# The causal mask of a Mamba-2 scan: a triangular select on GpSimd in place of a product on TensorE

### What does this kernel compute?

```python
dA = dtc * A
cum = jnp.cumsum(dA, axis=2)
seg = cum[:, :, :, None, :] - cum[:, :, None, :, :]
tri = jnp.tril(jnp.ones((CHUNK, CHUNK), dtype=bool))
decay = jnp.where(tri[None, None, :, :, None], jnp.exp(seg), 0.0)
scores = jnp.einsum('bcin,bcjn->bcij', Cc, Bc)
att = scores[..., None] * decay * dtc[:, :, None, :, :]
y_intra = jnp.einsum('bcijh,bcjhp->bcihp', att, xc)
```

### Which lines change?

The constant matrix and the second matmul into each exponent bank are left out. The exponential is then taken of the whole square, and after the product with the scores GpSimd selects the triangle of `att` in place: 128 partitions by 512 elements, zero where the key is later than the query. A new semaphore orders the product and the select; `att_done` moves to the select. Three small tiles and two copies of the setup go as well.

```diff
@@ log_decays (TensorE)
                     nc.tensor.matmul(banks[b][:, :], tile_row[:, t], sums[:, :, :].rearrange("k h i -> k (h i)"),
-                                     start=True, stop=False)
-                    nc.tensor.matmul(banks[b][:, :], ident_r[:, :], never_r[:, :].unsqueeze(1).broadcast_to((P, HEADS, P)),
-                                     start=False, stop=True).then_inc(bank.filled_sem[b], 1)
+                                     start=True, stop=True).then_inc(bank.filled_sem[b], 1)
@@ attend (GpSimd)
                 pool.tensor_tensor(att[:, t % 2], decay[:, t], scm[:, t % 2].unsqueeze(1).broadcast_to((P, HEADS, P)),
-                                   ALU.mult).then_inc(att_done.sem, 1)
+                                   ALU.mult).then_inc(product_done.sem, 1)
+                pool.wait_ge(*product_done.at(at, t))
+                pool.sem_inc(waited, 1)
+                pool.affine_select(out=att[:, t % 2], in_=att[:, t % 2], compare_op=ALU.is_ge, fill=0.0, base=0,
+                                   pattern=[[0, HEADS], [1, P]], channel_multiplier=-1).then_inc(att_done.sem, 1)
                 pool.wait_ge(*carry_done.at(at, t // 2))
```

More of the change, by code:

```diff
@@ L162, in build @@
         upto = sb("upto", [P, P])
-        never = sb("never", [P, P])
         ones = sb("ones", [P, P])
-        ident_r = sb("ident_r", [P, P], F32R)
-        never_r = sb("never_r", [P, P], F32R)
         LOW = 32
@@ L466, in build @@
         xq_done = signal("xq_done", 1)
+        product_done = signal("product_done", TILES)
         att_done = signal("att_done", TILES)
@@ L1045, in _ @@
         def _(pool):
-            for s in (rstd1_done, rstd2_done, xv_done, xq_done, att_done, ce_done,
+            for s in (rstd1_done, rstd2_done, xv_done, xq_done, product_done, att_done, ce_done,
                       kept_done, hq_done, hv_done, rg_done, g_done, gpair_done, gsum_done):
@@ L1055, in _ @@
             pool.memset(upto[:, :], 1.0)
-            pool.memset(never[:, :], 0.0)
             pool.memset(sel, 0.0)
@@ L1063, in _ @@
                                pattern=[[1, P]], channel_multiplier=-1).then_inc(consts_done, 1)
-            pool.affine_select(out=never[:, :], in_=never[:, :], compare_op=ALU.is_ge, fill=NEVER, base=0,
-                               pattern=[[1, P]], channel_multiplier=-1).then_inc(consts_done, 1)
             pool.affine_select(out=sel, in_=sel, compare_op=ALU.not_equal, fill=1.0, base=0,
                                pattern=[[-1, TILES], [0, P]], channel_multiplier=1).then_inc(consts_done, 1)
-            pool.wait_ge(consts_done, 5)
+            pool.wait_ge(consts_done, 4)
             pool.affine_select(out=sel, in_=sel, compare_op=ALU.not_equal, fill=1.0, base=-LOW,
@@ L1325, in _ @@
             link(dve.tensor_tensor(dtb4[:, :], dtb4[:, :], bias[0:HEADS, MT - 1:MT], ALU.add))
-            dve.wait_ge(consts_done, 6)
+            dve.wait_ge(consts_done, 5)
             link(dve.tensor_scalar(diag4[:, :], ident[0:HEADS, 0:HEADS], dtb4[:, 0:1], None, ALU.mult))
@@ L1330, in _ @@
             link(dve.memset(own_cols[:, :, :, :].bitcast(F32), 0.0))
-            link(dve.tensor_copy(never_r[:, :], never[:, :]))
-            link(dve.tensor_copy(ident_r[:, :], ident[:, :]))
             link(dve.memset(tile_row[:, :, :].bitcast(F32), 0.0))
```

### What did one profiled run look like?

How to read it: one execution, slowest core, us unless ns; L and a number is a source line. 1 busy time by engine, 2 the same in 40 slices (tenths; PEclk the granted TensorE clock), 3 DMA queues, 4 the chain that set the end, 5 groups by cost and what they waited for, 6 DMA issues and landing times.

```text
span 2447.0 us, 45022 instructions
## 1 busy us (share of the span) xinstructions
PE 2311.4 (94%) x14146; PEld 1958.1 (80%) x14146; DVE 2018.7 (82%) x3782; ACT 1416.3 (58%) x2932; POOL 1349.8 (55%) x1284
## 2 busy tenths in 40 slices
PE   0599999999999999999999999999999999999998
PEld 0478888888888888888888888888888888888887
DVE  7778888988888988888887888888888898888884
ACT  0465666565666556656656656646656656566653
POOL 2065555665555566455566555556555566555555
PEclk9999999999999999999999999999999999999999
DMA  2000000000000000000000000000000000000000
GB/s 81 13 1 23 24 23 22 8 22 21 23 24 23 6 24 18 24 23 24 5 23 20 23 24 23 15 14 18 24 23 24 15 13 24 18 24 23 23 5 18
DMA packets 44453, 50.17 MB, mean 21 GB/s; under 512 B 3820, under 2 KB 39408, under 8 KB 44144
## 3 DMA queue, kind: packets, MB, share of 16 engines
q1 hardware_dynamic: 42104, 45.82, 6.2%
q10 hardware_dynamic: 2040, 0.54, 0.1%
HBM read 21.19 MB, written 16.78 MB: 16 GB/s over the span
## 4 chain that ended last, share of the span: by engine, by line
PE 73%; DVE 11%; issue 5%; DMA 3%; ACT 2%; POOL 1%; DVEq 1%; ACTq 0%; SPq 0%; POOLq 0%
PE bank L613 14%; PE bank L628 12%; PE bank L736 11%; PE bank L745 7%; DVE xcs L1429 6%; PE bank L714 5%; PE bank L709 3%; PE bank L701 3%; PE bank L600 2%; PE bank L726 2%; PE bank L684 2%; PE bank L690 2%; DMA u_in<-in_L_attn_u 2%; PE bank L666 1%; PE bank L652 1%
## 5 line engine op out<-in xcount | busy, mean ns | idle before, releaser
L1429 DVE SCALAR_TENSOR_TENSOR xcs<-xraw,cw,xcs 128x512 f32<-128x512 f32 x480 | 432.3, 953 | 3.0 <-ACT xcs L886 3.0
L736 PE MATMUL bank<-wdown_t,ht 128*128 128x256 f32 (+1 forms) x1536 | 379.4, 389 | 0.8 <-ACT ht L951 0.8
L628 PE MATMUL bank<-wgu_hi,xqt_hi 128*128 128x352 f32 x1024 | 347.5, 339 | 7.7 <-ACT arena L921 4.9
L628 PE MATMUL bank<-wgu_hi,xqt_lo 128*128 128x352 f32 x1024 | 331.4, 324 | 0.0
L628 PE MATMUL bank<-wgu_lo,xqt_hi 128*128 128x352 f32 x1024 | 331.0, 323 | 0.0
L736 PEld LDWEIGHTS bank<-wdown_t,ht 128*128 128x128 f32 (+1 forms) x1536 | 271.7, 190 | 72.3 <-issue 43.4
L1115 POOL TENSOR_TENSOR hv<-hv,hrs 128x704 f32<-128x704 f32 x128 | 177.9, 1390 | 245.7 <-DVE hrs L1451 245.7
L857 ACT ACTIVATE sg<-bank 128x352 f32<-128x352 f32 x256 | 112.1, 464 | 268.2 <-PE bank L628 267.5
L1136 POOL TENSOR_TENSOR gsq<-gsq 128x256 f32<-128x256 f32 x128 | 100.2, 783 | 283.7 <-ACT gsq L938 283.7
L1131 POOL TENSOR_TENSOR g<-g,arena 128x512 f32<-128x512 f32 x128 | 184.8, 1444 | 128.5 <-DVE g L1486 128.5
L745 PE MATMUL bank<-wout_t,g 128*128 128x256 f32 x1024 | 252.6, 389 | 0.0
(11 more groups left out here) (193 smaller groups left out, 5628.9 us busy)
## 6 DMA issues: line engine op xcount, KB each, us to landing
u_in<-in_L_attn_u SPq DMA_DIRECT2D x32, 512.0 KB, 3.5
out<-u_in SPq DMA_DIRECT2D x32, 512.0 KB, 2.9
arena<-xcs SPq DMA_DIRECT2D x64, 128.0 KB, 2.3
arena<-in_L_attn_in_proj_w SPq DMA_DIRECT2D x1, 1152.0 KB
hv<-in_L_ffn_w_down SPq DMA_DIRECT2D x1, 704.0 KB
arena<-in_L_ffn_w_gate SPq DMA_DIRECT2D x1, 640.0 KB
arena<-in_L_ffn_w_up SPq DMA_DIRECT2D x1, 640.0 KB
g<-in_L_attn_out_proj_w SPq DMA_DIRECT2D x1, 512.0 KB
```

Source lines behind the costliest of these rows:

```text
L628: mm = nc.tensor.matmul(banks[b][:, 0:FH], x[:, k, t * P:(t + 1) * P], wt[:, k, c0:c0 + FH], start=(n == 0), stop=(n == 3 * KT - 1))
L736: nc.tensor.matmul(banks[b][:, DIM:2 * DIM], ht[0:w, t % 2, k, :], wdown_t[0:w, k, :], start=(k == 0), stop=(k == FT - 1))
L1429: dve.scalar_tensor_tensor(out=xc[h][:, m, :], in0=xraw[:, m, j:j + BLOCK], scalar=cw[:, m, j:j + 1], in1=xc[h][:, m, :], op0=ALU.mult, op ...
```

### What were the times without the change?

| | before |
|---|---|
| median of 3 runs | 2449.26 us |
| profiled execution | 2448.72 us |
| its span, first to last instruction | 2447.0 us |
| TensorE matmul busy | 2311.4 us (94%) |
| VectorE busy | 2018.7 us (82%) |
| ScalarE busy | 1416.3 us (58%) |
| GpSimd busy | 1349.8 us (55%) |
| chain that ended last, by engine | TensorE 73%, VectorE 11%, issue 5%, DMA 3%, ScalarE 2%, GpSimd 1% |
| mean granted TensorE clock, share of full speed | 0.995 |

### Faster or slower?

The kernel now needs 2.2% more time.

The changed kernel takes 2505.22 us, the median of 4 runs (2503.32 to 2508.32), against 2450.12 us for the kernel before, run beside it (2446.77 to 2456.53): a ratio of 1.0218, 95% interval 1.0199 to 1.0236. It is slower by 2.2%, about 55 us or 1.7 us in each of the 32 blocks. The profiled execution took 2503.32 us with a span of 2501.5 us, 54.5 us more than before; the granted clock is 0.996 of full speed against 0.995, so the clock is no part of it.

The account below looks back on a forecast made before the run. TensorE and VectorE were taken to bound a block in turn, its time the sum of both legs. 29 us gained less 13 lost is 16; contention leaves 12 us less: 2437 us, 8 times in 10 between 2420 and 2452.

Parts of the forecast that it names:

- The predicted gain: In TensorE's leg of each block, four mask matmuls of 0.23 us come off the path: 128 in all, 29 us.
- a leg that TensorE sets alone: TensorE runs without a gap from the exponents to the next block's step sizes, for which VectorE waits 0.97 us.
- The select's price: In GpSimd's queue, four selects a block, 0.65 us each plus 0.1 us wait, mostly taken up by later idle time.
- One place has none: Behind the last tile's att GpSimd has no gap until rg; VectorE has 0.17 us to spare, then stands about 0.6 us.
- its deductions: At rg, some 0.2 us come back in a block because the root should be quicker while VectorE stands.
- The loss at rg: At the inverse root rg, in VectorE's leg, 0.4 us a block lost of 0.92 gained, 13 of 29 us.
- The way to a slower kernel: Select takes 1.1 us, slows VectorE by 0.3 us: 1.4 us a block lost against 0.92 gained, 2464 us.

### Why was the prediction wrong?

**The main cause of the measured outcome** is the place of the select in GpSimd's queue. It costs 0.92 us a tile with its wait, and it stands ahead of two tiny inverse roots that VectorE waits for. With each of these roots moved ahead of one product of GpSimd, all selects still there and still ahead of them, the time fell from 2505 to 2449 us; a kernel without any mask took 2445 us. So of some 60 us that the select cost, 56 went with a change of the queue's order alone. That the remaining 4 are all that the select's work costs is not shown, as the kernel without a mask did not have the moves.

**The predicted gain: 29 us for 128 matmuls of 0.23 us.** The step that failed is that the mask matmul lies on the path, in a leg that TensorE sets alone, so that its time comes off the block. The price was right: without it TensorE is 0.91 us ahead behind the exponents of a block. But the kernel got only about 8 us faster when the mask was left out altogether (ratio 0.9969), and its typical block took 72.52 us against 72.37 before. TensorE gave the lead back in waits for the next block's normed input and for the SiLU. At the block's start VectorE's wait was then ended by ScalarE's gates for 115.3 us in all instead of 44.5, and by TensorE for 17.0 instead of 55.9. The prediction looked at the leg on one engine and not at what ran beside it. ScalarE's queue is only the next releaser there: with its skip products moved out of the way that wait fell to 69.7 us, and the kernel without a mask still took 2444 us. What sets the pace of the block stays open.

**The select's price: 0.65 us and 0.1 us for the wait.** It measured 0.75 and 0.17 us on average. The smallest are 0.63 us, and it takes 1.08 us beside VectorE's products for the FP4 grid. This term was short by 0.17 us a tile and was not what decided.

**"One place has none" of the slack.** This step failed too: there were two. The prediction named `rg`, the inverse root of the RMS norm, and that is right: VectorE waited 20.4 us for it instead of 1.7, 0.6 us in a block, just what the prediction had before its deductions. It put nothing on the first root of the next block's norms, which stands behind the second tile's `att` and `ce`. There VectorE's wait rose from 36.2 to 64.7 us; moving `ce` behind the roots gave 17 us back. The trace of the kernel before had shown it: GpSimd stood idle ahead of that root in 9 of 32 blocks only, and in the other 23 its `ce` ended together with the root's input, so a delay of `ce` would reach the root.

**The loss at rg: 0.4 us in a block, 13 us.** The term was far too small: moving `rg` ahead of the gate product gave 36 us back, 1.1 us in a block. The prediction took 0.2 us off the wait, for a root that should run faster while VectorE stands; it still took 1.00 us. And it counted the wait alone. The later queue also put more of GpSimd's products beside VectorE's taps of the convolution: two taps that had taken 2.38 us took 2.87, and over the kernel the taps took 16.4 us more. The delay went on to `less_sum`, the bias of the exponents, for which TensorE then waited 38.3 us, a wait that did not exist before.

On that slowing, the Trainium skill says, in "SBUF — State Buffer", section "Who interferes with whom", that a VectorE instruction with two inputs in SBUF contends with a GpSimd instruction that reads SBUF. The trace agrees for the products: a tap has two such inputs, took 0.69 us (three in 2.07 us) where GpSimd was idle and 1.43 us (two in 2.87 us) while the gate product and then the root ran. It is the product that draws the taps out: three taps with only a root beside them took 2.06 us.

**The way to a slower kernel** was named with one of the two places, a select of 1.1 us beside VectorE's work and 1.4 us lost in a block against 0.92 gained; it came to 2464 us. It still took the full gain of the matmul and one place for two. Taken singly, the gain that did not come (some 20 us), the second root (17) and the loss at `rg` (36 for 13) are some 60 of the 68 us between 2437 and 2505.

### What carries over to other kernels?

On an engine with a fixed order, added work costs what it delays, not what it takes: list what stands behind it in the queue up to the next idle time, and for each see who waits and with how much slack, the smallest instructions included. If the engine stands idle ahead of an instruction in only some of the blocks, there is no slack on its side in the rest. And a leg is worth shortening only by as much as the next engine ends before it: look for the second releaser of the wait at the leg's end, and for the third behind it.

### What was not expected of the hardware?

A triangular select of 128x512 takes 0.635 us (median) on GpSimd, the same as one of 36x512 in the setup (0.627 us): the columns set the time. It is half of the product ahead of it (1.28 us), so as work it is cheap. An inverse root of 128x1 took 0.55 us where VectorE was idle and 1.00 us beside its taps, while the taps beside it took no longer. A VectorE instruction of 128x4, 0.17 us by itself, lasted up to 0.64 us, until GpSimd's product ended, in 23 of 32 blocks of the kernel before; no wait shows it. A wait of GpSimd for its own last instruction cost 0.17 us (median of 128).
